# Opening chunk of a two-branch graph layer: two units of the x2 branch as float32 products, the layer-norm branch one unit behind, its small tiles in groups

### What is the reference?

```python
def conv(x, a, eps, W, b):
    ax = a @ x
    h = ax + (1.0 + eps[0]) * ax
    for i in range(3):
        h = relu(h @ W[i].T + b[i])
    return h

h = maximum(layernorm(x), 0.0)
out1 = conv(h, adj, eps1, W1, b1)
out2 = conv(x2, adj, eps2, W2, b2)
out = x + concatenate((out1, out2), axis=1) @ Wm.T + bm
```

### What was edited?

Two units of the x2 branch in the opening chunk are multiplied straight from the loaded float32 tiles, one product for each block in place of three. The layer-norm branch of a unit is multiplied after the x2 branch of the unit that follows it. The statistics, the root and the scale and shift are made for five groups of one or two units in place of eight single ones. The first feature loads are issued by ScalarE, and the order of the other loads is changed. The split of the weights moves from GpSimd to ScalarE (high part) and VectorE (low part), after the opening chunk's own work, and there are 6 in place of 12 warm-up matmuls.

The diff, cut: the tiles of statistics are enlarged to two units and, where two engines share them, doubled; `scale_and_shift` has the same five instructions, on a group.

```diff
+    LN_GROUPS = ((0,), (1, 2), (3, 4), (5, 6), (7,))
+    GROUP_OF = {u: g for g, us in enumerate(LN_GROUPS) for u in us}
+
+    RAW_UNITS = 2
...
-    WARM_UP = 12
+    WARM_UP = 6
...
+                if isinstance(c, int) and c == 0 and RING <= u < RING + RAW_UNITS:
+                    sp.wait_ge(raw_unit_used, u + 1 - RING)
...
+            def load_x2(u):
                 if u >= X_SLOTS:
                     sp.wait_ge(feat2_lo_made, u + 1 - X_SLOTS)
+                if X_SLOTS <= u < X_SLOTS + RAW_UNITS:
+                    sp.wait_ge(raw_unit_used, u + 1 - X_SLOTS)
                 sp.dma_start(x2_rows[:, u % X_SLOTS], x2_tiles[u]).then_inc(x2_loaded[u % X_SLOTS], 16)
-                if u < FINE_LOADS:
-                    for j in range(JB):
-                        cols = slice(j * CW, (j + 1) * CW)
-                        done = fine_loaded[u * FINE_SIGNALS + j] if j < FINE_SIGNALS else raw_loaded[u]
-                        sp.dma_start(adj_raw[:, u, cols], adj_tiles[u][:, cols]).then_inc(done, 16)
-                else:
-                    load_unit(0, u)
+
+            for j in range(JB):
+                load_block(0, j)
+            load_block(1, 0)
+            load_block(1, 1)
+            load_x(1)
+            load_block(1, 2)
+            load_block(1, 3)
+            load_x2(2)
+            load_x(2)
+            for j in range(JB):
+                load_block(2, j)
+            for u in range(FINE_LOADS, U):
+                load_x2(u)
+                load_x(u)
+                load_unit(0, u)
...
-            pool.wait_ge(w_loaded, 16)
-            nc.gpsimd.tensor_copy(w_hi[:, :, :], w_raw[:, :, :]).then_inc(w_hi_made, 1)
-            pool.wait_ge(w_hi_made, 1)
-            nc.gpsimd.tensor_tensor(w_lo[:, :, :], w_raw[:, :, :], f32(w_hi[:, :, :]),
-                                    ALU.subtract).then_inc(w_lo_made, 1)
...
+            def std_of_group(g):
+                n = len(LN_GROUPS[g]) * JB
+                act.wait_ge(var_made, g + 1)
+                nc.scalar.activation(std[:, g % 2, :n], var_eps[:, g % 2, :n], ACT.Sqrt).then_inc(std_made, 1)
...
+            def high_of_first(u):
+                high_of_x2(u)
+                for j in range(JB):
+                    fine_high(u, j)
+
+            act.dma_start(x2_rows[:, 0], x2_tiles[0]).then_inc(x2_loaded[0], 16)
+            act.dma_start(x_rows[:, 0], x_tiles[0]).then_inc(x_loaded[0], 16)
+            act.dma_start(x2_rows[:, 1], x2_tiles[1]).then_inc(x2_loaded[1], 16)
...
+            high_of_x2(0)
+            fine_high(0, 0)
+            fine_high(0, 1)
+            std_of_group(0)
+            fine_high(0, 2)
+            fine_high(0, 3)
+            rectify(0)
+            high_of_first(1)
+            high_of_x2(2)
+            std_of_group(1)
+            for j in range(JB):
+                fine_high(2, j)
+            rectify(1)
+            high_of_first(3)
+            rectify(2)
+            std_of_group(2)
+            high_of_first(4)
+            rectify(3)
+            high_of_first(5)
+            std_of_group(3)
+            rectify(4)
+            high_of_first(6)
+            std_of_group(4)
+            rectify(5)
+            high_of_first(7)
+            rectify(6)
+            rectify(7)
+            act.wait_ge(w_loaded, 16)
+            nc.scalar.activation(w_hi[:, :, :], w_raw[:, :, :], ACT.Copy).then_inc(w_hi_made, 1)
...
+            def variances(g):
+
+                p, n = g % 2, len(LN_GROUPS[g]) * JB
+                for i, u in enumerate(LN_GROUPS[g]):
+                    dve.wait_ge(x_loaded[u % X_SLOTS], 16 * (u // X_SLOTS + 1))
+                    for j in range(JB):
+                        last = nc.vector.bn_stats(stats[:, i * JB + j, :], x_rows[:, u % X_SLOTS, j, :])
...
+            variances(0)
+            fine_low(0, 0)
+            fine_low(0, 1)
+            scale_and_shift(0)
+            fine_low(0, 2)
+            fine_low(0, 3)
+            variances(1)
+            for j in range(JB):
+                fine_low(1, j)
+            scale_and_shift(1)
+            for j in range(JB):
+                fine_low(2, j)
+            variances(2)
+            for j in range(JB):
+                fine_low(3, j)
+            scale_and_shift(2)
+            for j in range(JB):
+                fine_low(4, j)
+            variances(3)
+            for j in range(JB):
+                fine_low(5, j)
+            scale_and_shift(3)
+            variances(4)
+            for j in range(JB):
+                fine_low(6, j)
+            scale_and_shift(4)
+            for j in range(JB):
+                fine_low(7, j)
+            dve.wait_ge(w_loaded, 16)
+            dve.wait_ge(w_hi_made, 1)
+            nc.vector.tensor_tensor(w_lo[:, :, :], w_raw[:, :, :], f32(w_hi[:, :, :]),
+                                    ALU.subtract).then_inc(w_lo_made, 1)
...
+            def raw_aggregate(u):
+
+                b = FIRST_BRANCH
+                pe.wait_ge(x2_loaded[u], 16)
+                for j in range(JB):
+                    if j < FINE_SIGNALS:
+                        pe.wait_ge(fine_loaded[u * FINE_SIGNALS + j], 16)
+                    else:
+                        pe.wait_ge(raw_loaded[u], 16)
+                    s, cols = columns(u, j)
+                    last = nc.tensor.matmul(acc[b][:, :], x2_rows[:, u, j, :], adj_raw[:, s, cols],
+                                            start=(u == 0 and j == 0), stop=False)
+                last.then_inc(raw_unit_used, 1)
...
-                                     start=(u == 0 and j == 0), stop=False)
+                                     start=(not fine and u == 0 and j == 0), stop=False)
...
+            late = BRANCH_ORDER[1]
             for u in range(U):
-                for b in BRANCH_ORDER:
-                    first_aggregate(u, b)
+                if u < RAW_UNITS:
+                    raw_aggregate(u)
+                else:
+                    first_aggregate(u, FIRST_BRANCH)
+                if u > 0:
+                    first_aggregate(u - 1, late)
+            first_aggregate(U - 1, late)
```

More of the change, by code:

```diff
@@ L71, in gnn_layer_kernel @@
         x2_rows = sb("x2_rows", [P, X_SLOTS, JB, D])
[L72 to L79, removed]
+        stats = sb("stats", [P, 2 * JB, 6])
+        mean_var = sb("mean_var", [P, 2, 2 * JB, 2])
+        var_eps = sb("var_eps", [P, 2, 2 * JB])
+        std = sb("std", [P, 2, 2 * JB])
+        rstd0 = sb("rstd0", [P, 2 * JB])
+        newton = sb("newton", [P, 2 * JB])
+        rstd = sb("rstd", [P, 2, 2 * JB])
+        shift = sb("shift", [P, 2, 2 * JB])
         w_raw = sb("w_raw", [P, MATS, D])
@@ L114, in gnn_layer_kernel @@
         unit_used = sem("unit_used")
+        raw_unit_used = sem("raw_unit_used")
         stats_step = sem("stats_step")
@@ L145, in load_unit, with load_block @@
                     sp.wait_ge(lo_made, c * U + (u + 1 - RING))
+                if isinstance(c, int) and c == 0 and RING <= u < RING + RAW_UNITS:
+                    sp.wait_ge(raw_unit_used, u + 1 - RING)
                 sp.dma_start(adj_raw[:, u % RING, :], adj_tiles[c * U + u]).then_inc(raw_loaded[u % RING], 16)
+            def load_block(u, j):
+                cols = slice(j * CW, (j + 1) * CW)
+                done = fine_loaded[u * FINE_SIGNALS + j] if j < FINE_SIGNALS else raw_loaded[u]
+                sp.dma_start(adj_raw[:, u, cols], adj_tiles[u][:, cols]).then_inc(done, 16)
             def load_x(u):
@@ L151, in load_x @@
                 sp.dma_start(x_rows[:, u % X_SLOTS], x_tiles[u]).then_inc(x_loaded[u % X_SLOTS], 16)
-            for u in range(U):
-                load_x(u)
+            def load_x2(u):
                 if u >= X_SLOTS:
                     sp.wait_ge(feat2_lo_made, u + 1 - X_SLOTS)
+                if X_SLOTS <= u < X_SLOTS + RAW_UNITS:
+                    sp.wait_ge(raw_unit_used, u + 1 - X_SLOTS)
                 sp.dma_start(x2_rows[:, u % X_SLOTS], x2_tiles[u]).then_inc(x2_loaded[u % X_SLOTS], 16)
-                if u < FINE_LOADS:
-                    for j in range(JB):
-                        cols = slice(j * CW, (j + 1) * CW)
-                        done = fine_loaded[u * FINE_SIGNALS + j] if j < FINE_SIGNALS else raw_loaded[u]
-                        sp.dma_start(adj_raw[:, u, cols], adj_tiles[u][:, cols]).then_inc(done, 16)
-                else:
-                    load_unit(0, u)
+            for j in range(JB):
[13 more added lines that the diff above has]
+                load_unit(0, u)
                 if u == U - 2:
@@ L255, in high_of_x2 @@
                                      ACT.Copy).then_inc(feat2_hi_made, 1)
-            def std_of_x(u):
-                act.wait_ge(var_made, u + 1)
-                nc.scalar.activation(std[:, :], var_eps[:, :], ACT.Sqrt).then_inc(std_made, 1)
+            def std_of_group(g):
+                n = len(LN_GROUPS[g]) * JB
+                act.wait_ge(var_made, g + 1)
```

(25 more changed lines are left out.)

### What did one profiled run look like?

The page is one execution under the profiler, slowest core; times in us unless marked ns, Lnnn a source line. Parts: engine busy times, 40 slices in busy tenths (PEclk is TensorE's granted clock), DMA queues, the critical chain, the costliest instruction groups (busy, mean ns, idle before and its releaser), DMA issues.

```text
span 417.1 us, 4994 instructions
## 1 busy us (share of the span) xinstructions
PE 406.4 (97%) x1740; PEld 325.8 (78%) x1740; DVE 223.0 (53%) x278; ACT 219.1 (53%) x270; POOL 34.0 (8%) x37
## 2 busy tenths in 40 slices
PE   6999989999999999999999999999999999999995
PEld 2887768888888888888888888888888888888862
DVE  5899975452834456533645517345473345454234
ACT  4889893355553354554434555333555434455234
POOL 1433460000000000000100001000000001000010
PEclk9899999999999999999999999999999999999999
DMA  7998568532655518345383336654184551810010
GB/s 236 401 410 315 201 214 315 189 128 88 252 200 201 201 31 313 118 192 201 128 325 124 122 156 216 236 201 163 53 262 175 201 201 66 333 53 0 0 50 25
DMA packets 14598, 76.11 MB, mean 182 GB/s; under 512 B 1984, under 2 KB 1984, under 8 KB 6784
## 3 DMA queue, kind: packets, MB, share of 16 engines
q1 hardware_dynamic: 13392, 72.10, 46.3%
q0 software_dynamic: 1200, 3.93, 2.7%
HBM read 73.93 MB, written 2.10 MB: 182 GB/s over the span
## 4 chain that ended last, share of the span: by engine, by line
PE 84%; DVE 6%; ACT 6%; issue 2%; DMA 1%; SPq 1%; ACTq 0%; DVEq 0%
PE acc L393 25%; PE acc L397 24%; PE acc L394 24%; DVE adj_lo L360 3%; PE hidden L393 3%; PE hidden L397 3%; PE hidden L394 2%; ACT adj_hi L249 2%; DMA adj_raw<-adj_tiles 1%; DVE stats L328 1%; PE merged L393 1%; PE merged L397 1%; PE merged L394 1%; ACT x_rows L266 1%; ACT act_f L236 1%
## 5 line engine op out<-in xcount | busy, mean ns | idle before, releaser
L393 PE MATMUL acc<-adj_hi,feat_lo 128*128 128x512 f32 x448 | 175.0, 391 | 1.6 <-ACT act_f L229 1.6
L397 PE MATMUL acc<-adj_lo,feat_hi 128*128 128x512 f32 x448 | 174.8, 390 | 0.0
L394 PE MATMUL acc<-adj_hi,feat_hi 128*128 128x512 f32 x448 | 174.2, 389 | 0.0
L307 DVE TENSOR_TENSOR adj_lo<-adj_raw,adj_hi 128x2048 fp32r<-128x2048 f32 x56 | 128.0, 2326 | 23.8 <-ACT adj_hi L211 23.8
L314 DVE TENSOR_TENSOR act_lo<-act_f,act_hi 128x512 fp32r<-128x512 f32 x64 | 44.2, 691 | 124.7 <-ACT act_f L229 119.6
L211 ACT ACTIVATE adj_hi<-adj_raw 128x2048 fp32r<-128x2048 f32 x56 | 104.5, 1929 | 0.2 <-issue 0.2
L228 ACT ACTIVATE act_hi<-hidden,bias 128x512 fp32r<-128x512 f32 x42 | 28.9, 688 | 135.3 <-PE hidden L397 135.3
L393 PEld LDWEIGHTS acc<-adj_hi,feat_lo 128*128 128x128 f32 x448 | 84.1, 188 | 19.6 <-issue 2.0
L397 PEld LDWEIGHTS acc<-adj_lo,feat_hi 128*128 128x128 f32 x448 | 84.1, 188 | 18.2
L394 PEld LDWEIGHTS acc<-adj_hi,feat_hi 128*128 128x128 f32 x448 | 84.1, 188 | 17.8
L200 POOL DMA_DIRECT2D out_t<-y_sb x7 | 3.8, 547 | 317.7 <-DVE y_sb L322 317.7
(11 more groups left out here) (45 smaller groups left out, 200.2 us busy)
## 6 DMA issues: line engine op xcount, KB each, us to landing
adj_raw<-adj_tiles SPq DMA_DIRECT2D x61, 1024.0 KB, 5.0
x_rows<-x_tiles SPq DMA_DIRECT2D x16, 256.0 KB, 6.9
adj_raw<-adj_tiles SPq DMA_DIRECT2D x12, 256.0 KB, 7.0
x_res<-x_t POOLq DMA_DIRECT2D x8, 256.0 KB, 6.4
out_t<-y_sb POOLq DMA_DIRECT2D x7, 256.0 KB, 2.3
w_raw<-w_t SPq DMA_DIRECT2D x1, 512.0 KB, 8.2
out_t<-y_sb SPq DMA_DIRECT2D x1, 256.0 KB, 2.0
bias<-bias_t SPq DMA_DIRECT2D x1, 3.5 KB, 7.9
```

The lines of the kernel that those rows point to most:

```text
L307: nc.vector.tensor_tensor(adj_lo[:, u % RING, :], adj_raw[:, u % RING, :], f32(adj_hi[:, u % RING, :]), ALU.subtract).then_inc(lo_made, 1)
L393: nc.tensor.matmul(out, lhs_lo, rhs_hi, start=start, stop=False)
L394: nc.tensor.matmul(out, lhs_hi, rhs_hi, start=False, stop=False)
L397: return nc.tensor.matmul(out, lhs_hi, rhs_lo, start=False, stop=stop)
```

### How long did it take before?

| | before |
|---|---|
| time, median of 3 runs | 418.16 us (417.85 to 419.54) |
| span of the profiled execution | 417.1 us |
| TensorE matmul busy | 406.4 us (97%) |
| VectorE busy | 223.0 us (53%) |
| ScalarE busy | 219.1 us (53%) |
| GpSimd busy | 34.0 us (8%) |

### Faster or slower?

Slower: a run takes 0.63% more time than it did.

The changed kernel takes 421.27 us (420.87 to 421.92, 4 runs) against 418.38 us (417.85 to 419.54, 4 runs) of the kernel before beside it: a ratio of 1.0063, 95% interval 1.0044 to 1.0083. It is 0.6% slower. The profiled execution has a span of 420.3 us, against 417.1; it is the longest of its four, whose other spans are 419.1 to 419.5 us.

The account below looks back on a forecast made before the run. ScalarE was taken to pace the first 58 us: its last copy ending about 4 us earlier, less 2.8 us for the weight split, left a gain of 1.2 us, so 417.0 us, range 414.3 to 419.4.

Parts of the forecast that it names:

- The step that failed: Opening chunk: TensorE starts some 2 us sooner, loses some 3 us less to early waits, finishes near 52 us, off the path.
- The term that was mis-sized: ScalarE's way to the first accumulator: last copy about 4 us earlier, 2.8 us given back, accumulator empty some 1.2 us earlier.
- 2.8 us back for the weights: Before ScalarE's loop: high part about 1.0 us, VectorE's subtraction about 1.4 us, with handovers 2.8 us lost again.
- The 4 us: ScalarE's opening chunk: groups remove up to 6.4 us of waits, about 2 us given back; last copy at 49.4 us.
- The rival that the prediction named: TensorE idle about 5 us before the second chunk: clock drops, costing 3 us against 1.2 gained, 420.3 us; slower 0.15.
- The prediction's view that they cost nothing by their own work: TensorE, opening chunk: the float32 products lie off the path; even 0.5 us more for each of the eight is covered.

### Why was the prediction wrong?

**The main cause.** TensorE starved in the middle of the opening chunk. The change has TensorE take the layer-norm branch one unit behind, so it asks for the x2 low part of unit 2 before it needs layer-norm unit 1. GpSimd, which makes both, was left in the old order: layer-norm unit 1 first. That unit belongs to a group of two whose statistics wait for the loads of both, and its high part was made only at 22.1 us. So GpSimd stood idle for 5.76 us, though what it needed for x2 unit 2 had been ready since 16.94 us, and TensorE waited 5.07 us, until 24.74. Then it ran at a granted clock of about 0.5 (the 1.2 GHz level of 2.4) for some 6 us, which cost 3.0 us more in the profiled execution, the longest of four. At 24.7 us TensorE had 152 matmuls of 192 to go (a float32 product counted as the three that it replaces), the kernel before 132. At 0.227 us each, 152 end at 59.2 us at full clock; with the low clock it was 62.2, and the kernel before started its second chunk at 58.55. With GpSimd's order mended (the x2 low part of the next unit ahead of the layer-norm part) this wait went from the profile, and TensorE ended the chunk at 56.8 us in that profile. How much of the late layer-norm unit is the group's doing, no run shows.

**A second limit lies right behind.** ScalarE reads the first accumulator only when the weights have been split, at 59.8 us, 1.4 us later than before the change. With GpSimd's order mended alone the kernel took 421.55 us, with the weight split alone put back on GpSimd 421.08, as slow as the change's 421.27; with both 417.44, 0.33% under the kernel before (interval 0.22% to 0.44%). Two late paths meet at one point: mending either shows nothing, and only the pair shows what each costs, 3.6 us for the order on top of the weights and 4.1 us for the weights on top of the order. One end is open: with the order mended alone the profiled execution took 420.17 us, its second chunk starting 1.5 us later than before, and why its other runs took another 1.4 us is not shown. The other parts of the change (the groups, the order of the loads, the six warm-up matmuls fewer) were not undone one by one; with these two faults mended, all the rest together is worth 1.3 us.

**The step that failed.** The prediction said that TensorE finishes near 52 us and lies off the path, so that nothing done to it counts. It took the end of before, 56.9 us, subtracted 5 us for an earlier start and fewer waits at the start, and did not ask for new waits. It finished at 62.2 us and was the path. Even with GpSimd's order mended it finished at 56.8: the 168 matmuls left behind the float32 products at 14.89 us would have ended at 53.0 us at 0.227 us each; the other 3.8 us were lost at a granted clock of 1.00, 0.92 of them in a wait for VectorE. The prediction had read the waits of ScalarE on VectorE, but not the order of GpSimd against TensorE's new order, GpSimd being 8% busy. An engine that is mostly idle can hold the path by the order of its queue. The Trainium skill says of these queues, in "TensorE: Matmul & The Clock Gate", section "Architectural detail: the array is 16× 32×32, not 1× 128×128", that "GPSIMD is per-Q7 strict FIFO": what is queued first starts first. This trace agrees, with a ready subtraction that starts only at 23.42 us, behind one that could start at 22.19.

**The term that was mis-sized.** The prediction let ScalarE's last copy end 4 us earlier and gave 2.8 us back for the weights, a gain of 1.2 us on this chain, ScalarE's way to the first accumulator. Measured, the copy ended 2.1 us earlier (51.3 us against 53.4), and the weights gave 3.5 us back (from the copy's end to the loop 3.6 us, before 0.16): 1.4 us lost. The 4 us were to come from seven waits of 0.91 us for the statistics, 6.4 us; in the trace of the kernel before the seven are 5.8 us, as only five are of 0.91. With the waits for scale and shift ScalarE waited 6.2 us for VectorE before the change and still 5.0 after it, so the groups saved 1.2 us. Of the 5.0 us, 1.70 are a wait for the last group. This wait and the excess of the weights go back to one thing, which VectorE's and GpSimd's timelines of the changed kernel show side by side, first VectorE:

```profile
19.00 0.17 DVE L389 TENSOR_TENSOR newton<-rstd 128x8 f32<-128x8 f32 x1
...
37.50 1.29 DVE L389 TENSOR_TENSOR newton<-rstd 128x8 f32<-128x8 f32 x1
38.83 1.23 DVE L390 SCALAR_TENSOR_TENSOR newton<-newton,var_eps 128x8 f32<-128x8 f32 x1
...
52.37 2.14 DVE L444 TENSOR_TENSOR w_lo<-w_raw,w_hi 128x1024 fp32r<-128x1024 f32 x1 [2.59 <-ACT w_hi L325]
```

and GpSimd:

```profile
37.48 1.29 POOL L203 TENSOR_TENSOR feat_lo<-x_rows,feat_hi 128x512 fp32r<-128x512 f32 x1 [2.55 <-ACT feat_hi L283]
38.73 1.31 POOL L199 TENSOR_TENSOR feat_lo<-x_rows,feat_hi 128x512 fp32r<-128x512 f32 x1
...
52.15 1.29 POOL L203 TENSOR_TENSOR feat_lo<-x_rows,feat_hi 128x512 fp32r<-128x512 f32 x1
```

A product of eight elements a partition that takes 0.17 us alone takes 1.29 us when it starts beside GpSimd's subtraction, and ends with it. Two such operations in a chain, together 2.2 us longer than alone, stand ahead of the last group's statistics, for which ScalarE waited 1.70 us; this is read from the two timelines, no run took it apart. The weight's subtraction took 2.14 us where 1.4 was forecast: it started 1.1 us before GpSimd's last subtraction ended. In the kernel with GpSimd's order alone mended it started 0.3 us before that end and took 1.40 us. The Trainium skill's "SBUF — State Buffer", section "Who interferes with whom", says that a VectorE instruction with two SBUF inputs contends with a GpSimd instruction that reads SBUF and that the later one blocks; the trace agrees, 1.29 us against 0.17.

**The rival that the prediction named.** It held that a long idle time lowers TensorE's clock and that 3 us lost so make 420.3 us (417.0 and 3 are 420.0). That mechanism came, in the middle of the chunk rather than at its end: with 20 matmuls on zeros put into the wait, nothing else changed and the data as late as ever, the granted clock stayed at 1.00 and the kernel took 419.75 us, 1.5 us less. More was not to be had there, since TensorE's matmuls and ScalarE's chain then both end at 59.8 us. So the clock explains 1.5 of the 2.9 us lost, and 420.3 lies near the measured time by another sum.

**The float32 products.** The prediction's view that they cost nothing by their own work held. One takes 0.86 us against 0.68 for the three that it replaces, but they even brought TensorE ahead: 36 of its 192 matmuls were done at 17.93 us, without the float32 products, all else as changed, at 21.77, and before the change at 19.32. But the head start ran into a wait whose end did not move, so it lengthened the idle time and brought on the low clock: without these products the change took 419.60 us. With GpSimd's order and the weight split both mended the kernel with them was 0.6 us the faster (417.44 us against 418.05), which is not clear of the noise.

### What carries over to other kernels?

When the order in which one engine consumes is changed, reorder every engine that feeds it, the nearly idle ones first: a queue in the old order makes the reordered consumer wait for something that it does not need yet. An engine that is brought ahead of its inputs loses twice if its clock falls while it waits: here 36 matmuls were done 1.4 us earlier than before the change, then came 5.07 us of waiting and 3.0 us of low clock. And where undoing one part of a slow change shows nothing, undo two before either is cleared: here 421.55 and 421.08 us alone, 417.44 together.

### What did the runs show of the hardware?

- The same wait had different prices. After 5.07 us of idle time the low clock cost 3.0 us in one profile; after 5.08 us, with the same work ahead of and behind it, 1.6 us in another. After a wait of 1.74 us, and in one kernel after 3.21 us, the granted clock did not fall at all. After a wait of 0.93 us with further short ones around it the clock was 0.73 from 24 to 30 us in one kernel, and 1.00 in another with the same work and a wait of 0.92 us. What such a wait costs varies between executions and has to be given as a range.
- A 128x8 product on VectorE took 0.17 us alone and 1.29 us beside GpSimd's 128x512 subtraction, with the one behind it 2.5 us in place of 0.34.
- Eight float32 products of 128x512 took 8.74 us from the first to the next operation's start (6.02 to 14.76 us), waits for loads included, as two matmul records for each. From 10.44 to 13.45 us the records start 0.43 us apart, so one product takes 0.86 us where nothing is waited for; three reduced products take 0.68 us.
